# Expert choices batch by batch, products with unread results amid the first maxima, and the last group's results copied on two engines

### Which function is being tuned?

```python
xn = layernorm(x)
# attention
s = xn @ W_spin.T + b_spin
scores = (s @ W_J.T) @ s.T / sqrt(128)
local = softmax(scores) @ s
attn = tanh(beta * (s + mean(s) @ W_global.T + local))
# experts
logits = xn @ Wg.T + bg
top_vals, top_idx = top_k(logits, 2);  rw = softmax(top_vals)
gate, up = split(xn @ Wgu[e] + bgu[e])          # clipped at 7
y_e = ((up + 1) * gate * sigmoid(1.702 * gate)) @ Wd[e] + bd[e]
out = x + attn + sum(rw * y_e over the two experts)
```

### What does the change do?

The choices are made for each batch by itself: batch 0 in steps 7 to 11, batch 1 in steps 12 to 15, each on half-size operands. The pieces that follow come three steps sooner. GpSimd does half of the subtraction on the expert weights (`fold`) before it normalises chunks 6 and 7. TensorE makes 18 and 8 products whose results nobody reads after the first and second four of the first maxima. The last group's results are copied half by VectorE and half by ScalarE, ahead of the steps that went before the copy. Its core (renumbered waits are left out):

```diff
-        COUNT_AT = {19: 0, 21: 1}
+        COUNT_AT = {16: 0, 17: 1}
...
                     elif isinstance(g, int) and g == NG + 1:
-                        sp.wait_ge(y_ready, 2 * NG - 2)
+                        sp.wait_ge(y_last, 3)
+                        sp.wait_ge(y_ready, 2 * NG - 3)
...
+            def fold(k):
+                q = slice(k * NE // 4, (k + 1) * NE // 4)
+                g.tensor_tensor(w_f[:, q, 0:F2], w_f[:, q, 0:F2], wgu0[:, q], ALU.subtract).then_inc(wfold, 1)
+            scales(5)
+            pool.wait_ge(ld_e, 32)
+            pool.wait_ge(ld_e0, 16)
+            fold(0)
+            fold(1)
-            for c in range(5, NCH):
+            for c in range(6, NCH):
                 scales(c)
...
-            for c in range(2):
-                pool.wait_ge(route_dve, c + 1)
-                g.tensor_tensor(KEY, KEY, bc(rev, full, 1), ALU.mult).then_inc(route_pool, 1)
+            for b in range(NB):
+                tb = slice(b * TB, b * TB + TB)
+                for c in range(2):
+                    pool.wait_ge(route_dve, 3 * b + c + 1)
+                    g.tensor_tensor(KEY[:, tb], KEY[:, tb], bc(rev, half, 1), ALU.mult).then_inc(route_pool, 1)
...
+                pool.wait_ge(route_dve, 3 * b + 3)
+                g.tensor_tensor(oh3[:, tb], OH1[:, tb], OH2[:, tb], ALU.add).then_inc(oh_ready, 1)
...
+            def busy_products(n):
+                for _ in range(n):
+                    mm(O[:, 0, 3 * P:4 * P], ident[:], ident[:], start=True, stop=True)
...
+                if c < 2:
+                    pe.wait_ge(w_out, 3)
+                    busy_products((18, 8)[c])
...
                 if i == MOE_AT:
+                    pe.wait_ge(y_last, 3)
+                if i == 5 * TB:
                     pe.wait_ge(y_ready, 2 * NG - 3)
-                if i == 5 * TB:
-                    pe.wait_ge(y_ready, 2 * NG - 2)
...
-                if i == MOE_AT + 2:
-                    y_copy(NG - 1, 1)
...
+            exponent(MOE_AT + 2)
+            prob_hi(MOE_AT + 2)
+            act.wait_ge(y_out[1], 16 * ((NG - 1) // 2))
+            act.wait_ge(y_done, 2 * NG)
+            for a in range(2):
+                ins = A(yr[:, 1, 2 + a], O[:, 1, 2 * D * a:2 * D * a + 2 * D], ACT.Copy, scale=w_slot[:, NG - 1, 2 + a:3 + a])
+            ins.then_inc(y_ready, 1)
...
+            def choose(b, piece):
+                tb = slice(b * TB, b * TB + TB)
+                lg, key, oh1, oh2 = logit[:, tb], KEY[:, tb], OH1[:, tb], OH2[:, tb]
+                if piece == 0:
+                    dve.wait_ge(e_free, e_no["S", b, 7] + 1)
+                    dve.wait_ge(route_consts, 5)
+                    link(v.tensor_reduce(mk[:, 0, tb], lg, AX.X, ALU.max))
+                    v.tensor_tensor(key, lg, bc(mk[:, 0, tb], half, 2), ALU.is_equal).then_inc(route_dve, 1)
...
-            ROUTE_AT = {12: 0, 14: 1, 15: 2, 17: 3, 18: 4, 20: 5, 21: 6, 22: 7, 23: 8, 25: 9, 26: 10, 27: 11, 28: 12}
+            CHOOSE_AT = {7: (0, 0), 9: (0, 1), 10: (0, 2), 11: (0, 3), 12: (1, 0), 13: (1, 1), 14: (1, 2), 15: (1, 3)}
+            ROUTE_AT = {16: 4, 17: 5, 18: 6, 19: 7, 20: 8, 22: 9, 23: 10, 24: 11, 25: 12}
...
             prob_lo(MOE_AT + 1)
+            y_copy(NG - 1, 1, halves=1)
```

More of the change, by code:

```diff
@@ L450, in _ @@
             pool.wait_ge(xn_ready[NCH - 1], 1)
[L451 to L455, removed]
+            fold(2)
+            fold(3)
             pool.wait_ge(wfold, 4)
@@ L462, in _ @@
             g.memset(MASK[:, :, 0:1], 0.0).then_inc(route_consts, 1)
-            full, flat = [P, NT, NE], [P, NE, NT]
-            for c in range(2):
-                pool.wait_ge(route_dve, c + 1)
-                g.tensor_tensor(KEY, KEY, bc(rev, full, 1), ALU.mult).then_inc(route_pool, 1)
[L469 to L472, removed]
+            flat, half = [P, NE, NT], [P, TB, NE]
+            oh3 = ohb.rearrange("p (t e) -> p t e", t=NT)
+            for b in range(NB):
[3 more added lines that the diff above has]
+                    g.tensor_tensor(KEY[:, tb], KEY[:, tb], bc(rev, half, 1), ALU.mult).then_inc(route_pool, 1)
+                if b:
+                    pool.wait_ge(exp_dlt, 1)
+                    g.tensor_scalar(mk[:, 7], mk[:, 5], 1.0, None, ALU.add).then_inc(share, 1)
+                pool.wait_ge(route_dve, 3 * b + 3)
+                g.tensor_tensor(oh3[:, tb], OH1[:, tb], OH2[:, tb], ALU.add).then_inc(oh_ready, 1)
             pool.wait_ge(share, 2)
@@ L475, in _ @@
             INC_E, TOT_E = (w.rearrange("p (e t) -> p e t", e=NE) for w in (bufs[4], bufs[3]))
-            pool.wait_ge(route_dve, 4)
+            pool.wait_ge(route_dve, 7)
             g.tensor_tensor(INC_E, INC_E, TOT_E, ALU.subtract).then_inc(route_pool, 1)
-            pool.wait_ge(route_dve, 5)
-            pool.wait_ge(route_pool, 3)
+            pool.wait_ge(route_dve, 8)
+            pool.wait_ge(route_pool, 5)
             g.tensor_tensor(INC_E, INC_E, bc(small[:, 4], flat, 2), ALU.add).then_inc(route_pool, 1)
-            pool.wait_ge(route_dve, 6)
+            pool.wait_ge(route_dve, 9)
             g.tensor_tensor(KEY, OH1, RANK, ALU.mult).then_inc(route_pool, 1)
@@ L692, in count_pairs @@
                 o = e_bank("R", k)
-                pe.wait_ge(oh_ready, 1)
+                pe.wait_ge(oh_ready, 2)
                 mm(o, (onesb, tri)[k][:], ohb, start=True, stop=True).then_inc(e_fill, 1)
@@ L952, in step @@
                 k, j = divmod(i, TB)
-                if not MOE_AT <= i < MOE_AT + 2:
+                if not MOE_AT <= i < MOE_AT + 3:
                     exponent(i)
@@ L974, in step @@
                     mean_out(i // 4 - 2)
-                if i == 19:
+                if i == 16:
                     act.wait_ge(e_fill, e_no["R", 0] + 1)
-                    act.wait_ge(route_dve, 3)
+                    act.wait_ge(route_dve, 6)
                     A(bufs[3].rearrange("p (e t) -> p e t", e=NE), E.rearrange("p (t e) -> p e t", t=NT),
                       ACT.Copy).then_inc(e_free, 1)
-                if i == 16:
+                if i == 14:
                     act.wait_ge(dlt, 1)
@@ L1180, in _ @@
             full = [P, NT, NE]
-            def route(piece):
[L1183 to L1201, removed]
@@ new lines, in _ @@
+            half = [P, TB, NE]
+            def choose(b, piece):
[6 more added lines that the diff above has]
+                    v.tensor_tensor(key, lg, bc(mk[:, 0, tb], half, 2), ALU.is_equal).then_inc(route_dve, 1)
+                elif piece == 1:
+                    dve.wait_ge(route_pool, 2 * b + 1)
+                    link(v.tensor_reduce(mk[:, 1, tb], key, AX.X, ALU.max))
+                    link(v.tensor_tensor(oh1, key, bc(mk[:, 1, tb], half, 2), ALU.is_equal))
+                    link(v.scalar_tensor_tensor(out=lg, in0=oh1, scalar=-BIG, in1=lg, op0=ALU.mult, op1=ALU.add))
+                elif piece == 2:
+                    link(v.tensor_reduce(mk[:, 2, tb], lg, AX.X, ALU.max))
+                    v.tensor_tensor(key, lg, bc(mk[:, 2, tb], half, 2), ALU.is_equal).then_inc(route_dve, 1)
+                    if b:
+                        v.tensor_tensor(mk[:, 4], mk[:, 2], mk[:, 0], ALU.subtract).then_inc(dlt, 1)
+                elif piece == 3:
+                    dve.wait_ge(route_pool, 2 * b + 2)
+                    link(v.tensor_reduce(mk[:, 3, tb], key, AX.X, ALU.max))
+                    v.tensor_tensor(oh2, key, bc(mk[:, 3, tb], half, 2), ALU.is_equal).then_inc(route_dve, 1)
@@ L1202, in route @@
+            def route(piece):
+                if piece == 4:
                     dve.wait_ge(share, 1)
@@ L1207, in route @@
                     v.tensor_copy(small[:, 0], INC_E[:, :, NT - 1]).then_inc(route_dve, 1)
-                    dve.wait_ge(route_dve, 4)
+                    dve.wait_ge(route_dve, 7)
                 elif piece == 6:
@@ L1219, in route @@
                     dve.wait_ge(e_fill, e_no["R", 1] + 1)
-                    dve.wait_ge(route_pool, 4)
+                    dve.wait_ge(route_pool, 6)
                     v.tensor_tensor(RANK, E.rearrange("p (t e) -> p t e", t=NT), INC_E.rearrange("p e t -> p t e"),
@@ L1226, in route @@
                     c = piece - 9
-                    dve.wait_ge(route_pool, 5 + c)
+                    dve.wait_ge(route_pool, 7 + c)
                     link(v.tensor_reduce(mk[:, 6], (KEY, TOT)[c], AX.X, ALU.add))
@@ L1293, in step @@
                     global_in(GLOBAL_AT[i - 1])
+                if i in CHOOSE_AT:
+                    choose(*CHOOSE_AT[i])
                 if i in ROUTE_AT:
@@ L1350, in _, with y_copy @@
             expert_step(NG - 1, 1, rows=False)
-            def y_copy(g, u):
+            def y_copy(g, u, halves=2):
                 dve.wait_ge(y_out[u], 16 * (g // 2))
-                for h in range(2):
+                for h in range(halves):
                     dve.wait_ge(y_done, 2 * g + h + 1)
```

### Where does the old version spend its time?

The page is one execution under the profiler, slowest core; times in us unless marked ns, Lnnn a source line. Parts: engine busy times, 40 slices in busy tenths (PEclk is TensorE's granted clock), DMA queues, the critical chain, the costliest instruction groups (busy, mean ns, idle before and its releaser), DMA issues.

```text
span 374.3 us, 5956 instructions
## 1 busy us (share of the span) xinstructions
PE 331.1 (88%) x1778; PEld 276.9 (74%) x1779; DVE 308.6 (82%) x619; ACT 258.1 (69%) x511; POOL 205.0 (55%) x268
## 2 busy tenths in 40 slices
PE   1878999989899999999497999999879999989980
PEld 1766788766687778888387999999758787768750
DVE  5787976899988999998548999888738998987765
ACT  2555677766798787687335889888667586578761
POOL 4352890124577777777404444434117777777770
PEclk9987999999999999999979999999989999999997
DMA  5999501000011211212223677775533345445441
GB/s 141 331 323 373 205 3 32 1 2 28 28 50 51 77 48 55 86 50 78 86 62 86 201 225 240 229 212 174 169 85 111 99 110 174 128 125 147 121 126 44
DMA packets 41359, 45.97 MB, mean 123 GB/s; under 512 B 3770, under 2 KB 33082, under 8 KB 41330
## 3 DMA queue, kind: packets, MB, share of 16 engines
q1 hardware_dynamic: 36162, 32.94, 28.1%
q0 software_dynamic: 5168, 12.67, 11.8%
HBM read 23.46 MB, written 22.12 MB: 122 GB/s over the span
## 4 chain that ended last, share of the span: by engine, by line
POOL 36%; PE 27%; DVE 16%; issue 13%; DMA 5%; ACT 2%; POOLq 0%; SPq 0%; DVEq 0%; ACTq 0%
POOL slots_x L507 17%; POOL made L537 9%; POOL gy L537 8%; PE PS L546 5%; PE PS L547 5%; PE PS L548 5%; DVE mx L1106 4%; PE PS L599 2%; PE PS L651 2%; DVE pl L1091 2%; DMA xy<-slots_x 2%; PE PS L776 2%; PE PS L761 2%; DVE stats L1062 1%; PE PS L778 1%
## 5 line engine op out<-in xcount | busy, mean ns | idle before, releaser
L911 ACT ACTIVATE PS<-PS 128x512 f32<-128x512 f32 x128 | 74.8, 585 | 45.4 <-PE PS L548 43.8
L1091 DVE TENSOR_TENSOR pl<-PS,ph 128x512 fp32r<-128x512 f32 x128 | 87.7, 685 | 20.1 <-ACT ph L922 19.5
L1106 DVE TENSOR_REDUCE mx<-PS 128x1 f32<-128x512 f32 x128 | 84.3, 682 | 10.7 <-PE PS L599 10.5
L922 ACT ACTIVATE ph<-PS 128x512 fp32r<-128x512 f32 x128 | 76.6, 598 | 12.7 <-PE PS L548 1.1
L507 POOL DMA_INDIRECT slots_x<-xn,posu x64 | 64.0, 1000 | 19.7 <-issue 17.1
L546 PE MATMUL PS<-ph,rows 128*128 128x512 f32 x128 | 52.3, 408 | 5.3 <-ACT yr L1018 2.6
L599 PE MATMUL PS<-xT,gq 128*128 128x512 f32 x128 | 49.6, 425 | 6.0 <-DVE mx L1106 5.5
L546 PE MATMUL PS<-gq,xT 128*128 128x512 f32 x128 | 53.0, 414 | 1.5 <-ACT gq L927 0.8
L547 PE MATMUL PS<-pl,rows 128*128 128x512 f32 x128 | 50.8, 397 | 0.0
L548 PE MATMUL PS<-ph,rows 128*128 128x512 f32 x128 | 50.6, 395 | 0.0
L548 PE MATMUL PS<-gq,xT 128*128 128x512 f32 x128 | 50.3, 393 | 0.0
(11 more groups left out here) (198 smaller groups left out, 685.9 us busy)
## 6 DMA issues: line engine op xcount, KB each, us to landing
slots_y<-yr SPq DMA_DIRECT2D x20, 512.0 KB, 3.2
slots_x<-xs SPq DMA_DIRECT2D x1, 5120.0 KB, 21.9
xy<-slots_x SPq DMA_DIRECT2D x20, 256.0 KB, 3.0
xn<-in_L_attn_x SPq DMA_DIRECT2D x8, 256.0 KB, 5.3
w_f<-in_L_ffn_Wgu SPq DMA_DIRECT2D x1, 2048.0 KB, 12.8
late<-in_L_ffn_Wgu SPq DMA_DIRECT2D x1, 2048.0 KB, 18.4
xs<-in_L_attn_x SPq DMA_DIRECT2D x8, 256.0 KB, 3.1
out_y<-made SPq DMA_DIRECT2D x7, 256.0 KB, 3.1
```

The lines of the kernel that those rows point to most:

```text
L911: A(S[:, n % 3], S[:, n % 3], ACT.Exp).then_inc(exp_done, 1)
L922: A(ph[:, i % RING], S[:, n % 3], ACT.Copy).then_inc(s_hi, 1)
L1091: v.tensor_tensor(dst, S[:, n % 3], high.bitcast(F32), ALU.subtract).then_inc(s_lo, 1)
L1106: v.tensor_reduce(mx4[:, a, c:c + 1], MX[:, n % 2], AX.X, ALU.max).then_inc(mx_free, 1)
```

### How long did it take before?

| What | Before |
|---|---|
| Median of 3 runs | 373.71 us |
| Profiled execution, its own time | 376.06 us |
| Its span in the trace | 374.3 us |
| TensorE busy | 331.1 us (88%) |
| VectorE busy | 308.6 us (82%) |
| ScalarE busy | 258.1 us (69%) |
| GpSimd busy | 205.0 us (55%) |

### What happened to the run time?

Run time went down by 2.4%.

The changed kernel takes 365.12 us (median of 4 runs, 364.72 to 366.67) against 374.22 us before (4 runs, 373.0 to 375.66). The ratio is 0.9759, 95% interval 0.9725 to 0.9794: faster by 2.4%, 9.1 us. The profiled executions lie further apart, with spans of 363.3 and 374.3 us, because that of the kernel before was one of its slower ones.

A forecast was written before the change was run, and what follows sets the result against it. Two chains of indirect DMAs on GpSimd, scatter and gather, were taken to bound the kernel. Scatter, gather and start summed to 373.7 - 5.5 - 3 - 0.5 = 364.7 us, between 361 and 369.5 us.

The forecast's parts named there:

- The choices' term: Scatter: choices in earlier steps and scatter ahead of three steps' work give slots 6 us sooner, experts about 5.5 us sooner.
- The copy's term: Gather: last group's results, copied earlier on two engines, ready 3.4 us sooner; some 3 us counts at the end.
- The failed step: Start: products fill a gap with clock at 0.7 to 0.8; delay and full clock about cancel, perhaps 0.5 us gained.
- The forecast's way to the other side: Products hold up first maxima 5 us, TensorE waits for counts, scatter no sooner: 376 us; chance of slower 0.03.

### Why the prediction held, and which of its terms was wrong

Forecast were 364.7 us, between 361 and 369.5; 365.12 us was measured. That the sum came out so close is luck: two errors cancelled.

**Main cause: the expert choices, batch by batch and three steps sooner.** With the choices put back alone the changed kernel takes 372.92 us instead of 365.12; with the choices alone (and the early fold) the old kernel takes 364.70 us instead of 373.38. So they are worth 7.8 to 8.7 us. Before, TensorE idled 5.5 us for the scattered slots, and the granted clock of the work just behind was 0.50 (188 to 192 us), the lower of its two levels; with the slots known at 88.56 us instead of 95.80 the scatter is done before TensorE asks for it.

**The choices' term was too small: 5.5 us forecast, 7.8 measured.** The prediction expected the slots 6 us sooner and TensorE's work on the experts 5.5 us sooner, idle time and "a little" from VectorE's relief together. The slots came 7.2 us sooner. Against the kernel with the choices put back alone, and counted from the first attention step, TensorE reads the slots back 6.1 us sooner: 4.7 us of idle time, and 1.4 us because the attention steps ahead of it end sooner. So this much was nearly right. What the sum left out is 1.9 us behind that point, 1.4 of it in the work just behind the idle time, which ran at the lower clock: 7.05 us from the read-back to the first product of an expert, against 5.69.

Without the split, with the choices only moved ahead, the kernel takes 368.56 us: the lead of three steps is 4.4 us of the gain, the split by batch 3.4 us. In the changed kernel the slots lie ready 1.6 us before TensorE reads them, so past that point the scatter cannot be the reason. The attention steps ahead of it ran sooner, since VectorE sets their pace between 67 and 90 us (22.37 of 23 us busy) and half of the choices left for steps where it had room: from 58 to 98 us it waited 0.5 us with the split and 4.6 us without. Part of the 3.4 us may have another cause: without the split TensorE waited 2.61 us at step 16 for GpSimd's sum of the choices, and no run tells the two apart.

**The copy's term was right: 3 us forecast, 3.6 us measured.** Forecast was that the last group's results would be ready 3.4 us sooner once the copy no longer stood behind a step of ScalarE that waits for TensorE, and that some 3 us would reach the end. They were ready 0.93 us after the last product instead of 4.41, and with the old copy put back alone the kernel took 368.74 us. The end followed since the gather's chain, not TensorE, sets it (TensorE came sooner too, since it no longer waits 2.59 us for the copy): from the first gather to the end every kernel took 94.3 to 95.2 us.

**The failed step: what the unread products delay and what a full clock gives back were to "about cancel, perhaps a gain of 0.5 us".** The 26 products cost about 3 us. Left out alone they made the changed kernel 362.13 us; added alone to the kernel before they made it 376.53 us instead of 373.38 (ratio 1.007, 1.0035 to 1.0104). With them the granted clock was 1.00 from 24 to 28 us, against 0.65 in the run without. But they take 6.2 us of TensorE's time (4.22 and 1.99), where the gap that they were to fill is 1.87 us, and the next maxima queue behind them, so that VectorE waits 1.83 us for maxima to reduce. From the first maxima to step 1 the kernels with them take 21.7 us, those without them 20.5, 19.3 and 18.2 us, the last with no loss of clock at all (1.00 from 24 to 28 us). So even the longest spell at the lower clock cost less than the products.

**The forecast's way to the other side**, with the products delaying the start and the tighter pieces holding TensorE at the counts until 376 us, was half true. The maxima behind the first 18 products came 4 us later, but of that 1.2 to 3.5 us were left at the first attention step. TensorE did not wait at the counts in the changed kernel; without the split it did.

### What carries over to other kernels?

Where one engine idles for a long chain of DMAs, look upstream for the engine that decides when the chain may start: here moving VectorE's pieces ahead was worth 7.8 us where the idle time that went was 4.7 us, because the same engine also set the pace of the steps before the wait (1.4 us) and the work behind the wait no longer ran at the lower clock (1.4 us). Work that only keeps a clock up has to fit the gap it fills, counted in that engine's own time, and stand behind the work that another engine waits for (no run tried products that do both); price the low clock by the stretch it lengthens, not by the clock's ratio. A copy that releases a long chain belongs ahead of any step that waits for something else.

### What did the runs show of the hardware?

TensorE's start is not equally fast from run to run. The first six products (line 622 or 621) took 1.65 us in the changed kernel and 0.94 us in the one with the old copy, whose program is the same up to there, and the first maxima came at 18.06 and 16.55 us. The profile grants a clock of 1.00 there in both, so the cause is not shown. A lower clock would fit: four transposes took 1.06 us there against 0.60, and at the read-back 1.09 us ahead of a stretch granted 0.50 and 0.66 us at 1.00. The two rows of TensorE's timeline, of the changed kernel:

```profile
12.99 1.65 PE L622 MATMUL PS<-ident 128*128 128x128 f32 x6 [0.57 <-DVE Hl L1171]
```

and of the kernel with the old copy:

```profile
13.04 0.94 PE L621 MATMUL PS<-ident 128*128 128x128 f32 x6 [0.86 <-DVE Hl L1165]
```

Further on the granted clock does differ: behind the same gap of 1.87 us it was 0.65 from 24 to 28 us in the run with the products left out and 1.00 in the run with the choices alone. So two traces of such a kernel may differ by 1.5 us at the start with no cause in the change; stretches counted from a common event compare better than spans.

Halving an operand does not halve its time on VectorE. The comparison that marks an expert, in the changed kernel from 56 to 80 us and in the kernel before (busy us, mean ns of one):

```profile
L1219 DVE TENSOR_TENSOR late<-late,mk 128x256 f32<-128x256 f32 x2 | 0.9, 426 | 0.1
```

```profile
L1191 DVE TENSOR_TENSOR late<-late,mk 128x512 f32<-128x512 f32 x1 | 0.7, 693 | 0.0
```

On 128x512 it took 693 ns, in two halves of 426 ns it costs 0.16 us more. The Trainium skill ("VectorE: DVE Perf Modes", section "The TRN2 errata — SBUF-src ops pay a fixed extra latency per instruction") gives (N + 151) / 0.96 ns for an fp32 addition of two tensors with N elements per partition. Taken as an estimate for the comparison, that is 424 ns at 256 elements and 691 ns at 512, and these traces agree within 2 ns. The split paid in spite of it, because the first half ran where VectorE had time.
